# Six score tiles summed in PSUM and collected once, condition products split over two more engines

## What was changed

In the first half, VectorE adds the score products of tiles 0 to 5 in a PSUM region that is free until the softmax weights are spread; the last addition writes to SBUF, and TensorE collects this sum once, then tiles 6 and 7. TensorE's collects of tiles 0 to 3 between the keys and queries of tile 4 are gone; the remaining three stand after the first keys of the second half. Of the eight condition products, tiles 0 to 3 stay with VectorE; tiles 4 to 7 are multiplied by GpSimd and summed along the row by ScalarE. The low part of the second half's x goes from VectorE to GpSimd in one operation. VectorE does the condition differences after the first softmax weights and one score product.

```diff
+SUMMED = 6
+FIRST_COLLECTS = 1 + NC - SUMMED
+POOL_COND = [4, 5, 6, 7]
+DVE_COND = [c for c in range(NC) if c not in POOL_COND]
...
+        score_sum = alpha
...
@@ keys_of
+                if (h, c) == (1, 0):
+                    before.append(((0, 1, 0), second_x_low_ready, 1))
...
@@ collect_scores
-                if n == 0:
+                first = c == 0
+                if h == 0 and c < SUMMED:
                     pe.wait_ge(collect_in_sb, 16)
-                if h == 1 and c == 0:
-                    pe.wait_ge(wv_used, NC)
-                pe.wait_ge(score_term_ready, n + 1)
-                src = score_term[n % S_SLOTS]
-                taps = TAPS + 1 if c == 0 else TAPS
+                    pe.wait_ge(score_sum_ready, SUMMED - 1)
+                    src, first = score_term[0], True
+                else:
+                    if h == 1 and c == 0:
+                        pe.wait_ge(wv_used, len(DVE_COND))
+                    pe.wait_ge(score_term_ready, n + 1)
+                    src = score_term[n % S_SLOTS]
+                taps = TAPS + 1 if first else TAPS
                 for g in range(GROUPS):
                     mm = pe.matmul(logits[h][g * STRIP:(g + 1) * STRIP, 0:taps], collect[:, 0:STRIP], src[:, 0:taps, group(g)],
-                                   start=c == 0, stop=c == NC - 1)
+                                   start=first, stop=c == NC - 1)
...
@@ the tensor engine's order
                 keys_of(0, c)
-                if c == 4:
-                    for cc in range(4):
-                        collect_scores(0, cc)
                 queries_of(0, c)
-            pe.wait_ge(x_low_ready, sum(X_PIECES))
+            pe.wait_ge(x_hi_ready, sum(X_PIECES))
             for c in range(NC):
                 keys_of(1, c)
                 if c == 0:
-                    for cc in range(4, NC):
+                    for cc in range(SUMMED - 1, NC):
                         collect_scores(0, cc)
...
@@ scalar
+            def cond_sum(c):
+                act.wait_ge(cond_product_ready, POOL_COND.index(c) + 1)
+                act.activation(raw_slot(("v", c)), raw_slot(("v", c)), ACT.Copy,
+                               accum_out=cond_value[:, c:c + 1]).then_inc(cond_summed, 1)
...
             act.activation(spread[:], spread_raw, ACT.Copy).then_inc(spread_ready, 1)
+            for c in POOL_COND[:2]:
+                cond_sum(c)
             exp_of(0)
             for c in range(NC):
                 keys_out(1, c)
+                if c == 0:
+                    for cc in POOL_COND[2:]:
+                        cond_sum(cc)
...
@@ vector
+            def sum_scores(c):
+                dve.wait_ge(score_term_ready, c + 1)
+                if c > 1:
+                    dve.wait_ge(score_sum_ready, c - 1)
+                dst = score_term[0][:, 0:TAPS] if c == SUMMED - 1 else score_sum
+                dve.tensor_tensor(dst, score_sum, score_term[c % S_SLOTS][:, 0:TAPS],
+                                  ALU.add).then_inc(score_sum_ready, 1)
...
             for c in range(NC):
                 score_terms(0, c)
-                if c == 5:
-                    x_low(1, 0)
-                for cc in {5: (0, 1), 6: (2, 3, 4), 7: (5, 6, 7)}.get(c, ()):
+                if 1 <= c < SUMMED:
+                    sum_scores(c)
+                for cc in {5: (0,), 6: (1, 2, 3)}.get(c, ()):
                     cond_value_of(cc)
-            cond_differences()
             logits_shifted(0)
             softmax_weights(0)
             score_terms(1, 0)
+            cond_differences()
             score_terms(1, 1)
...
@@ gpsimd
             for _ in range(len(POOL_LOW) - NC):
                 weight_low(next(lows))
+            second_x_low()
+            for c in POOL_COND:
+                cond_product(c)
             for c in range(3):
                 weight_low(next(lows))
```

More of the change, by code:

```diff
@@ L178, in build @@
         x_low_ready = sem("x_low_ready")
+        second_x_low_ready = sem("second_x_low_ready")
         neg_bk_ready = sem("neg_bk_ready")
@@ L185, in build @@
         score_term_ready = sem("score_term_ready")
+        score_sum_ready = sem("score_sum_ready")
         scores_collected = sem("scores_collected")
@@ L197, in build @@
         wv_used = sem("wv_used")
+        cond_product_ready = sem("cond_product_ready")
+        cond_summed = sem("cond_summed")
         att_hi_ready = sem("att_hi_ready")
@@ L220, in low_done, with cond_value_done @@
             return w_low_dve, DVE_LOW.index(item) + 1
+        def cond_value_done(c):
+            if c in POOL_COND:
+                return cond_summed, POOL_COND.index(c) + 1
+            return wv_used, DVE_COND.index(c) + 1
         def raw_slot(item):
@@ L251, in load @@
                     if before[0] == "v":
-                        sp.wait_ge(wv_used, before[1] + 1)
+                        sp.wait_ge(*cond_value_done(before[1]))
                     else:
@@ L529, in weight_low, with x_low @@
                                   ALU.subtract).then_inc(w_low_dve, 1)
[L531 to L534, removed]
+            def x_low(n):
+                k = x_piece(0, n)
+                dve.wait_ge(x_hi_ready, n + 1)
+                dve.tensor_tensor(x_lo[:, 0, k, :], x_raw[:, 0, k, :], x_hi[:, 0, k, :].bitcast(F32),
                                   ALU.subtract).then_inc(x_low_ready, 1)
@@ L538, in score_terms @@
                 n = SEQ[h, c]
-                if n >= S_SLOTS:
-                    dve.wait_ge(scores_collected, n - S_SLOTS + 1)
+                dst = score_sum if n == 0 else score_term[n % S_SLOTS][:, 0:TAPS]
+                if h == 0 and c >= S_SLOTS + 1:
+                    dve.wait_ge(score_sum_ready, c - S_SLOTS)
+                if h == 1:
+                    dve.wait_ge(scores_collected, FIRST_COLLECTS + max(c - S_SLOTS + 1, 0))
                 dve.wait_ge(q_done, n + 1)
@@ L544, in score_terms @@
                     dve.wait_ge(small_in, 16)
-                dve.scalar_tensor_tensor(score_term[n % S_SLOTS][:, 0:TAPS], each_tap(ps_q[n % 2][:, 0:HALF]),
+                dve.scalar_tensor_tensor(dst, each_tap(ps_q[n % 2][:, 0:HALF]),
                                          bq[:, c:c + 1], window(c, h), ALU.add, ALU.mult).then_inc(score_term_ready, 1)
+            def sum_scores(c):
[5 more added lines that the diff above has]
+                                  ALU.add).then_inc(score_sum_ready, 1)
             def value_terms(h, c):
@@ L577, in cond_differences @@
             def cond_differences():
-                dve.wait_ge(wv_used, NC)
+                dve.wait_ge(wv_used, len(DVE_COND))
+                dve.wait_ge(cond_summed, len(POOL_COND))
                 dve.wait_ge(neg_cond_ready, NC)
@@ L587, in logits_shifted @@
             def logits_shifted(h):
-                dve.wait_ge(scores_collected, (h + 1) * NC)
+                dve.wait_ge(scores_collected, FIRST_COLLECTS + h * NC)
                 n = step(dve.tensor_reduce(peak[:], logits[h].rearrange("p j n -> p n j"), AX.X, ALU.max))
@@ L617, in _ @@
             lows = iter(DVE_LOW)
-            x_low(0, 0)
-            x_low(0, 1)
+            x_low(0)
+            x_low(1)
             weight_low(next(lows))
-            x_low(0, 2)
-            x_low(0, 3)
+            x_low(2)
+            x_low(3)
             dve.wait_ge(small_in, 16)
@@ L677, in weight_low, with second_x_low, cond_product @@
                                    ALU.subtract).then_inc(w_low_pool, 1)
+            def second_x_low():
+                pool.wait_ge(x_hi_ready, sum(X_PIECES))
+                pool.tensor_tensor(x_lo[:, 1], x_raw[:, 1], x_hi[:, 1].bitcast(F32),
+                                   ALU.subtract).then_inc(second_x_low_ready, 1)
+            def cond_product(c):
+                pool.wait_ge(*raw_arrived(("v", c)))
+                pool.wait_ge(cond_in, 16)
+                pool.tensor_tensor(raw_slot(("v", c)), raw_slot(("v", c)), cond[:], ALU.mult).then_inc(cond_product_ready, 1)
             def pair_taps(h, c):
```

## What the kernel has to compute

```python
q = (x @ WQ_w + WQ_b).reshape(Bx, Lx, nh, d)          # x (4, 1024, 512), 16 heads of 64
k = (x @ WK_w + WK_b).reshape(Bx, Lx, nh, d)
ak = (ax @ WK_w + WK_b).reshape(Bx, 1, nh, d)         # ax (4, 512): the condition
av = (ax @ WV_w + WV_b).reshape(Bx, 1, nh, d)
pad_k = jnp.pad(k, ((0, 0), (1, 1), (0, 0), (0, 0)))
k_shift = jnp.stack([pad_k[:, t:Lx + t] for t in range(3)], axis=3)
K = jnp.concatenate([akb, k_shift], axis=3)           # akb, avb: ak, av for each token
V = jnp.concatenate([avb, k_shift], axis=3)
scores = jnp.einsum('blhd,blhjd->blhj', q, K) / jnp.sqrt(jnp.float32(d))
alphas = jax.nn.softmax(scores, axis=-1)
att = jnp.einsum('blhj,blhjd->blhd', alphas, V).reshape(Bx, Lx, nh * d)
return x + att @ WO_w + WO_b
```

## Where the time went without the edit

| | before |
|---|---|
| time, median of 3 runs (lowest to highest) | 92.77 us (92.5 to 93.12) |
| the profiled execution's own time | 92.73 us |
| its span, slowest core (core 5) | 90.9 us |
| spans of all cores | 89.6 to 90.9 us |
| granted TensorE clock | 1.0 on all cores |
| TensorE busy | 85.5 us (94%) |
| VectorE busy | 60.8 us (67%) |
| GpSimd busy | 52.3 us (58%) |
| ScalarE busy | 34.8 us (38%) |
| share of the chain that ended last | PE 73%, DMA 9%, DVE 8% |

### Its profile

One profiled execution on the slowest core, in us unless ns is written; L12 is line 12 of the kernel. 1 busy time (PEld: TensorE's weight loads), 2 busy tenths in 40 slices (PEclk: granted clock), 3 DMA queues, 4 the chain that ended last, 5 costly groups with the idle time before them and its releaser, 6 DMA issues.

```text
span 90.9 us, 1658 instructions; the slowest of 8 cores (89.6 to 90.9 us)
## 1 busy us (share of the span) xinstructions
PE 85.5 (94%) x638; PEld 73.7 (81%) x638; DVE 60.8 (67%) x98; ACT 34.8 (38%) x83; POOL 52.3 (58%) x56
## 2 busy tenths in 40 slices
PE   5999889999999999999999999999999999999960
PEld 4767679998899998699999799979588856886830
DVE  1074234134044999978994988998865899888960
ACT  6225298645819350039625303332230042224100
POOL 0050089999975500007879999999940089796000
PEclk9999999999999999999999999999999999999999
DMA  1998989889999967896862200000004990000083
GB/s 19 300 186 234 307 279 209 214 199 313 276 251 322 243 144 148 287 254 232 140 178 53 101 0 7 0 0 0 0 0 50 210 196 12 4 0 0 0 330 132
DMA packets 7592, 13.25 MB, mean 146 GB/s; under 512 B 1056, under 2 KB 1312, under 8 KB 7584
## 3 DMA queue, kind: packets, MB, share of 16 engines
q1 hardware_dynamic: 7056, 12.10, 48.2%
q0 software_dynamic: 528, 1.05, 6.6%
HBM read 12.10 MB, written 1.05 MB: 145 GB/s over the span
## 4 chain that ended last, share of the span: by engine, by line
PE 73%; DMA 9%; DVE 8%; SPq 2%; issue 2%; POOL 1%; DVEq 1%; ACT 1%
PE ps_q L294 25%; PE ps_k L294 21%; DMA raw<-in_wk 9%; PE ps_o L349 6%; PE ps_k L376 4%; PE ps_k L372 3%; PE ps_k L373 3%; PE ps_o L372 2%; DVE value_terms_apart L554 2%; PE ps_o L373 2%; PE ps_o L376 2%; POOL wk_lo L676 1%; DVE wk_lo L566 1%; DVE raw L574 1%; DVE value L561 1%
## 5 line engine op out<-in xcount | busy, mean ns | idle before, releaser
L676 POOL TENSOR_TENSOR wk_lo<-raw,wk_hi 128x512 fp32r<-128x512 f32 x8 | 10.3, 1288 | 11.5 <-ACT wk_hi L440 11.5
L676 POOL TENSOR_TENSOR wo_lo<-raw,wo_hi 128x512 fp32r<-128x512 f32 x8 | 10.6, 1340 | 10.6 <-ACT wo_hi L440 10.6
L554 DVE SCALAR_TENSOR_TENSOR value_terms_apart<-keys,key_to_value,ps_s 128x768 f32<-128x768 f32 x12 | 12.0, 1003 | 1.3 <-PE ps_s L362 1.3
L683 POOL TENSOR_TENSOR pair_value<-value_terms_apart 128x256 f32<-128x256 f32 x11 | 8.5, 770 | 6.8 <-DVE value_terms_apart L554 6.7
L464 ACT ACTIVATE keys<-ps_k,neg_cond_key 128x257 f32<-128x257 f32 (+1 forms) x16 | 7.6, 476 | 11.1 <-PE ps_k L294 11.0
L545 DVE SCALAR_TENSOR_TENSOR score_terms_apart<-ps_q,biases,keys 128x768 f32<-128x768 f32 x8 | 8.1, 1012 | 5.0 <-PE ps_q L294 5.0
L294 PE MATMUL ps_k<-x_hi,wk_hi 128*128 128x258 f32 (+1 forms) x64 | 10.8, 289 | 0.6 <-ACT wk_hi L440 0.6
L294 PE MATMUL ps_k<-x_lo,wk_hi 128*128 128x258 f32 (+1 forms) x64 | 11.0, 288 | 0.1
L294 PE MATMUL ps_q<-x_hi,wq_hi 128*128 128x256 f32 x64 | 11.0, 291 | 0.0
L294 PE MATMUL ps_k<-x_hi,wk_lo 128*128 128x258 f32 (+1 forms) x64 | 10.6, 285 | 0.1
L294 PE MATMUL ps_q<-x_hi,wq_lo 128*128 128x256 f32 x64 | 10.5, 283 | 0.0
(11 more groups left out here) (76 smaller groups left out, 156.6 us busy)
## 6 DMA issues: line engine op xcount, KB each, us to landing
raw<-in_wk SPq DMA_DIRECT2D x8, 256.0 KB, 6.2
raw<-in_wq SPq DMA_DIRECT2D x8, 256.0 KB, 6.2
raw<-in_wv SPq DMA_DIRECT2D x8, 256.0 KB, 6.1
raw<-in_wo SPq DMA_DIRECT2D x8, 256.0 KB, 4.8
x_raw<-in_xT SPq DMA_DIRECT2D x4, 258.0 KB, 5.7
raw<-in_x SPq DMA_DIRECT2D x4, 256.0 KB, 3.1
raw<-in_bo POOLq DMA_DIRECT2D x1, 1024.0 KB, 10.3
out<-raw SPq DMA_DIRECT2D x3, 256.0 KB, 2.1
```

What stands on the lines that cost most here:

```text
L554: dve.scalar_tensor_tensor(value_term[n % V_SLOTS], window(c, h), key_to_value[:, c:c + 1], alpha, ALU.add, ALU.mult).then_inc(value_term_ ...
L676: pool.tensor_tensor(w_lo[w][:, c, :], raw_slot(item), w_hi[w][:, c, :].bitcast(F32), ALU.subtract).then_inc(w_low_pool, 1)
L683: pool.tensor_tensor(pair_value[:, n % PAIRS, :], own[:, 0, :], own[:, 1, :], ALU.add).then_inc(pair_ready, 1)
```

## Expected

The prediction took TensorE to bound the kernel where the change acts. Savings of 1.7 us at the interrupted queries and 0.6 us at the remaining collects summed to 2.3 us; it forecast 90.6 us, range 89.9 to 92.0.

## Measured

The kernel now needs 1.4% less time.

| | before | after |
|---|---|---|
| time, median of 20 runs each | 93.0 us | 91.62 us |
| ratio after to before | | 0.9859, 95% interval 0.9837 to 0.9881 |
| profiled execution, slowest core's span | 90.9 us | 90.1 us |
| spans of all cores | 89.6 to 90.9 us | 88.3 to 90.1 us |
| TensorE busy | 85.5 us | 83.1 us |

What follows compares the result with a forecast made beforehand.

Steps and rivals of the forecast that it cites:

- the sum: TensorE's collects: 1.7 us from the interruption between keys and queries of tile 4, 0.6 us at the remaining three; 2.3 us.
- the wait for VectorE's last score product: At the collects after the second half's first keys: 0.2 us of the about 1.8 us that four collects took.
- The additions fit: First half: five VectorE additions of 768 columns, about 1.0 us each, fit as TensorE takes 2.9 us per tile, VectorE about 2.0.
- the tightest point: GpSimd's x_lo for the second half: takes 2.6 us, ends near 32.3 us, while TensorE wants it at 32.7 us.
- The condition products: GpSimd's condition products end near 37 to 38 us, and VectorE uses the sums near 40 us.
- behind that everything shifts as one, since the second half keeps its order: After the first softmax: the rest shifts as one, because the second half's order is unchanged.
- nothing waited for it: First softmax: starts some 3 us earlier, but nothing had waited for it.
- strongest rival: Slow GpSimd x_lo and condition products or late weight tiles stall TensorE, delay value products: about 94 us; slower by over 1%: 0.05.

Runs made afterwards that it cites:

- both repairs: Changed kernel with the exponential ahead of ScalarE's condition row sums and one GpSimd wait before the second half's value tile 3 addition: 90.48 us against 93.29 us, ratio 0.9702.

## Review

### Why the prediction was right, and where it fell short

The prediction was 90.6 us, in a range of 89.9 to 92.0 us, from 92.77 us: a saving of about 2.2 us (its sum came to 2.3 us). Measured were 91.62 us against 93.0 us, 1.4% or 1.3 us. The direction and the range held, but about 1 us of the saving did not reach the end, and one step failed.

**The main cause is TensorE's queue.** It bounds the kernel, and five collects of the first half left it. Between the keys of tile 4 and the first keys of the second half that saved 1.80 us (the sum said 1.7), and at the remaining collects 0.57 us (said 0.6): 2.37 us against 2.3 us forecast. Of the 0.57 us, the wait for VectorE's last score product was more than the 0.2 us that the sum gave it: with only the moves off VectorE, and all eight collects left, this stretch was 0.38 us shorter. The two halves of the change, run each by itself, show whose work this is. The summed tiles alone gave a ratio of 0.984 (0.978 to 0.990); the moves to GpSimd and ScalarE alone gave 1.000 (0.996 to 1.004).

**The additions fit.** They were put at 1.0 us each and took 0.96 us, in the slack that VectorE had in the first half.

**GpSimd's x_lo was called the tightest point and was none.** It was put at 2.6 us and took 2.42 us, done 1.1 us before TensorE wanted it. The condition products ended at 37.0 us on the mean of the cores (said 37 to 38), and VectorE used the sums at 39.2 us (said 40). The mean hides what mattered: from core to core the products ended between 35.4 and 39.0 us, as their weight tiles landed.

**The step that failed is "behind that everything shifts as one, since the second half keeps its order".** The order was kept, but 1.03 us of 2.37 us was given back there, in two places.

- 0.56 us went between the second spread of softmax weights and the last matmul. VectorE makes the low part of each value tile from two operands in SBUF. In the changed kernel a GpSimd addition starts just ahead of three of these operations, and they take 0.91 us where they took 0.48 us. Before, GpSimd stood still for 0.48 us ahead of one addition, and this put the two engines out of each other's way for the rest of the kernel. Five more GpSimd instructions move that standstill elsewhere: with the sums alone the stretch was 18.07 us, and with five idle one-column products added on GpSimd 18.64 us, as in the changed kernel. Holding that one addition back by 0.46 us with a wait gave the 0.56 us back.
- 0.47 us went before the last collect of scores. On three cores the weight tiles of the condition products landed late, ScalarE stood at their row sums ahead of the first exponential, and the value products started 0.7 to 1.7 us later behind the spread than before. On the latest core two small VectorE operations, now beside GpSimd's subtractions, took 0.90 and 1.16 us in place of 0.17 us each. The first softmax did start 3.0 us earlier, as said, but "nothing waited for it" looked at TensorE only; VectorE's value work and GpSimd's additions behind it had no slack. On four other cores it was again a low part of 0.92 us. With the exponential ahead of the row sums the loss was gone on all eight cores, and the ratio was 0.975 (0.971 to 0.979). The sums alone and the moves alone had no such loss (1.51 us in this stretch, as before). The prediction's strongest rival, late weight tiles and so late value products, priced at 94 us, came true in this small part.

With both repairs the kernel took 0.970 (0.965 to 0.976) of the time before, and the stretch from the keys of tile 4 to the end was 65.42 us against 67.94 us: the 2.37 us and a little more. So the sum was right for TensorE. What was missing was what VectorE and GpSimd do to each other, and the late row sums ahead of the exponential. The Trainium skill, "SBUF — State Buffer", section "SBUF: two separate sides", says that a VectorE operation with two SBUF inputs and a GpSimd operation that reads SBUF take a shared pair of ports as an exclusive lock, and that whichever starts first has it for the whole instruction. The trace agrees: 0.48 us against 0.91 us for the low part with two SBUF inputs, 0.73 us against 0.93 us for the GpSimd addition that starts while the low part runs, and 1.00 us both alone and beside GpSimd for the product with one operand in PSUM.

The moves, meant to relieve VectorE, gave 0.73 us at the collects against the sums alone, and beside the sums they cost 0.47 and 0.56 us later. The summed tiles alone were as fast as the whole change.

### What to carry to other kernels

Take work out of the queue of the engine that bounds the kernel and sum it, but do not stop at "the rest shifts along": look at which pairs of operations on VectorE and GpSimd start next to each other, and what a shift or a few more instructions does to who goes first. Where a low part at twice its usual time stands on the way to the bounding engine, a wait that holds the other engine back can be a gain. A row sum or product that waits for a load does not belong ahead of an exponential in an in-order queue if any core's load can land late, and a mean over cores does not show the core that is late.

### What the runs showed of the hardware

- Tiny VectorE operations suffer most: a 128x8 addition and a 128x8 subtraction of two SBUF operands take 0.17 us each before, and 0.90 and 1.16 us when GpSimd's 1.3 us subtractions run beside them. The additions of score tiles, with one operand in PSUM, take 0.96 us beside the same kind of subtraction.
- GpSimd stands still at places that go with its instruction stream, the same on all eight cores: 0.48 us ahead of one addition before, about 2 us ahead of its transfer in the changed kernel and in the one with five more one-column products. The profile shows nothing that GpSimd waited for in the second, and for the first only its own addition, which had ended. A load of 8 KB on the instruction queue stands close to each; that it is the cause is not shown.
- Such a standstill can be useful: with 0.48 us of it ahead of one addition the end came 0.56 us earlier, and a wait of 0.46 us put in the same place did the same.
